# Node order for the sums of layer two, x1 kept as rows, and the scales passed through DRAM

**Profile.** How to read it: one execution, slowest core, us unless ns; L and a number is a source line. 1 busy time by engine, 2 the same in 40 slices (tenths; PEclk the granted TensorE clock), 3 DMA queues, 4 the chain that set the end, 5 groups by cost and what they waited for, 6 DMA issues and landing times. The chain is left out here.

```text
span 2621.8 us, 26301 instructions
## 1 busy us (share of the span) xinstructions
PE 2537.4 (97%) x8370; PEld 1530.6 (58%) x8370; DVE 1732.7 (66%) x1910; ACT 1424.1 (54%) x1618; POOL 1963.9 (75%) x1636
## 2 busy tenths in 40 slices
PE   6999999999999999999999999999999999999977
PEld 3555655565666566656666566665655655666434
DVE  4776776577657766675667566675566665666766
ACT  4666675567556655674546544466444465444223
POOL 4777698679878888698878978778778788786122
PEclk8999999999999999999999999999999999999998
DMA  9999999889989997999889889897898977887995
GB/s 276 260 255 263 237 239 246 199 187 227 268 196 227 242 247 191 225 248 227 212 237 207 216 203 239 221 223 184 208 248 208 238 186 201 218 220 179 305 254 117
DMA packets 495025, 588.82 MB, mean 225 GB/s; under 512 B 18340, under 2 KB 453544, under 8 KB 494888
## 3 DMA queue, kind: packets, MB, share of 16 engines
q10 hardware_dynamic: 243040, 315.59, 47.8%
q1 hardware_dynamic: 251848, 271.55, 43.0%
HBM read 548.80 MB, written 38.27 MB: 224 GB/s over the span
## 5 line engine op out<-in xcount | busy, mean ns | idle before, releaser
L1046 DVE TENSOR_TENSOR sq_all<-lg,sq_all 128x1024 f32<-128x1024 f32 x512 | 624.0, 1219 | 706.3 <-ACT lg L661 706.3
L881 PE MATMUL lg<-q_sb,k_sb 128*128 128x512 f32 x3072 | 946.6, 443 | 24.0 <-DVE sq_all L1046 23.3
L900 PE MATMUL acc<-sq_all,m_sb 128*128 128x512 f32 x2048 | 968.2, 595 | 0.0
L1039 DVE STREAM_TRANSPOSE adjT<-nat 128x1024 f32<-128x1024 f32 x784 | 942.6, 1225 | 35.4 <-DMA nat<-in_adj 31.0
L661 ACT ACTIVATE lg<-lg,small 128x1024 f32<-128x1024 f32 x512 | 554.6, 1083 | 587.2 <-PE lg L881 572.5
L881 PEld LDWEIGHTS lg<-q_sb,k_sb 128*128 128x128 f32 x3072 | 580.7, 190 | 318.6 <-issue 177.7
L482 POOL TENSOR_TENSOR degp<-degp,adjT 128x512 f32<-128x512 f32 x496 | 636.2, 1283 | 63.2 <-DVE adjT L1039 22.0
L488 POOL TENSOR_TENSOR adj_lo<-adjT,adj_hi 128x1024 fp32r<-128x1024 f32 x214 | 507.0, 2375 | 216.8 <-ACT adj_hi L668 216.3
L484 POOL TENSOR_TENSOR degp<-degp,adjT 128x512 f32<-128x512 f32 x496 | 636.0, 1282 | 38.9
L657 ACT ACTIVATE sq_all<-adjT 128x1024 f32<-128x1024 f32 x512 | 538.0, 1051 | 103.6 <-DVE adjT L1039 90.8
L900 PEld LDWEIGHTS acc<-sq_all,m_sb 128*128 128x128 f32 x2048 | 385.6, 190 | 292.2 <-issue 255.2
(11 more groups left out here) (110 smaller groups left out, 751.8 us busy)
## 6 DMA issues: line engine op xcount, KB each, us to landing
nat<-in_adj SPq DMA_DIRECT2D x392, 512.0 KB, 7.7
nat<-in_adj ACTq DMA_DIRECT2D x392, 512.0 KB, 10.1
k_sb<-k_split ACTq DMA_DIRECT2D x56, 1024.0 KB, 10.9
m_sb<-messages ACTq DMA_DIRECT2D x56, 512.0 KB, 11.7
y_s<-y_split SPq DMA_DIRECT2D x21, 512.0 KB, 12.8
k_split<-k_sb SPq DMA_DIRECT2D x8, 1024.0 KB, 8.5
q_split<-sT SPq DMA_DIRECT2D x14, 512.0 KB, 10.2
q_sb<-q_split ACTq DMA_DIRECT2D x14, 512.0 KB, 11.4
```

What stands on the lines that cost most here:

```text
L881: last = nc.tensor.matmul(lg[g % 2][:, bank(slot)], k_sb[j % 2][:, kp, tile_at(2 * t.v + slot)], q_sb[:, qp, bank(h)], start=(kp == 0 and ...
L900: last = nc.tensor.matmul(acc[:, bank(h)], m_sb[j % 2][:, tile_at(2 * t.v + slot)], sq[g % SQR][:, bank(slot)], start=(at in (0, V) and sl ...
L1039: nc.vector.transpose(adjT[t.n % RING][:, :].rearrange("p (k c s) -> p k c s", k=2, s=BLK), nat[ch.buf][:, :, 2 * t.v * BLK:(2 * t.v + 2) ...
L1046: nc.vector.tensor_tensor(sq[g % SQR][:, :], lg[g % 2][:, :], sq[g % SQR][:, :], ALU.mult).then_inc(gated, 1)
```

**Starting point.**

| | before |
|---|---|
| median of 3 runs | 2618.43 us (2614.45 to 2621.06) |
| the profiled execution, own time | 2623.92 us |
| its span in the profile | 2621.8 us |
| TensorE busy | 2537.4 us (97%) |
| GpSimd busy | 1963.9 us (75%) |
| VectorE busy | 1732.7 us (66%) |
| ScalarE busy | 1424.1 us (54%) |
| moved by DMA | 588.82 MB, 495025 packets, mean 225 GB/s |
| mean granted clock of TensorE | 0.988 |

**Reference program.**

```python
# layer one (adj is also the recency prior, so the gate has adj * adj)
messages = x @ W_msg + b_msg
probs = sigmoid((messages @ W_q) @ (messages @ W_k).T / sqrt(128) + gate_bias)
aggregated = (probs * adj * adj) @ messages
updated = relu(concatenate([x, aggregated], axis=1) @ W_upd + b_upd)
out = (updated - mean) * rsqrt(var + 1e-5) * ln_gamma + ln_beta
x1 = layernorm(x + out)
# layer two
a_hat = adj + eye
d_inv_sqrt = rsqrt(sum(a_hat, axis=-1))
h = (a_hat * d_inv_sqrt[:, None] * d_inv_sqrt[None, :]) @ x1
result = layernorm(x1 + relu(h @ W1 + b1))
```

**Patch.** The hop sums are added into sT in node order, and the transposed y is permuted when it is added instead. In z_rows one matmul takes every eighth node of a block, so partition m holds nodes 8m to 8m+7 of the block, and the output and x1 of one partition are 4 KB in one piece in DRAM. x1 is written to DRAM as rows of 512 B, in four DMAs from SyncE's queue instead of one from ScalarE's. The scales are needed in the new order too: after each range they are written to DRAM (four DMAs of 4 B pieces), and read back once in the new order after the last range (32 B pieces), into space that the update's weights have left. The output store of a block is one DMA of 4 KB pieces instead of four of 512 B pieces. The diff leaves out only declarations, semaphore names and the copies of the calls in the step loop.

```diff
--- before.py
+++ after.py
@@ -35,10 +35,10 @@
 EXTRA = 1
 
 MID = dict(cols=-20, beta=-16, evac0=-3, deg=0, evac1=1, deg_rd=1, upd=3, rows=3, rows_rd=4, relu=5, stat1=7, inv1=8,
-           norm1a=12, norm1b=13, gamma=14, affine=16, stat2=18, inv2=18, norm2a=21, norm2b=22, ya=23, yb=24, x1=24,
+           norm1a=12, norm1b=13, gamma=14, affine=16, stat2=18, inv2=18, norm2a=21, norm2b=22, ya=23, yb=24, x1=27, scales=16, scales_in=20,
            yhi=25, ylo=25, keep=27, yt0=26, yadd0=27, yt1=28, yadd1=29)
 LAST = dict(MID, upd=2, rows=2, rows_rd=3, relu=3, stat1=4, norm1a=4, norm1b=4, gamma=5, affine=5, stat2=7,
-            ya=7, yb=7, norm2a=8, norm2b=8, x1=8, yt0=10, yadd0=11, yt1=10, yadd1=11)
+            ya=7, yb=7, norm2a=8, norm2b=8, x1=10, scales=7, scales_in=10, yt0=10, yadd0=11, yt1=10, yadd1=11)
 HALVES = (range(KT // 2), range(KT // 2, KT))
 FIN = dict(res=0, z=1, scale=2, bias=2, stat=3, inv=3, norm=5, out=5)
 PRO = dict(xt=0, xt_rd=1, mt=1, mt_rd=2, m=2, m_rd=3, qhi=3, qlo=4, k=4, khi=5, klo=5, keep=6)
@@ -234,6 +235,7 @@
         y_rows = agg_col[:, :]
         f_res, f_t = ([t[:, :] for t in two] for two in (m_sb, (degp, rows_sb)))
         f_o = f_t
+        dinv_n = w_ut[:, 0:NC * KT]
 
         acc = ctx.enter_context(nc.psum_tensor("acc", [P, CW], F32))
         hop_ps = ctx.enter_context(nc.psum_tensor("hop_ps", [P, CW], F32))
@@ -276,6 +278,9 @@
         def by_slot(t):
             return t.rearrange("p (k d) -> p k d", k=KT)
 
+        def by_node(t, k):
+            return t.rearrange("p (m k) -> p k m", k=KT)[:, k, :]
+
         def bank(b):
             return slice(b * RB, (b + 1) * RB)
 
@@ -345,11 +350,9 @@
             return max(t.hop for t in gates[rg * RANGE:(rg + 1) * RANGE] if t.col == c)
 
         def store_half(eng, half):
-            for a in range(A):
-                first = (NC - 1) * CW + a * (CW // A) + half * (CW // A // 2)
-                dst = out[first:first + CW // A // 2, :].rearrange("(k r) d -> r k d", r=BLK)
-                src = by_slot(f_o[1][a * BLK:(a + 1) * BLK, :])[:, half * KT // 2:(half + 1) * KT // 2, :]
-                eng.dma_start(dst, src).then_inc(out_done[1], DMA)
+            part = slice(half * KT // 2, (half + 1) * KT // 2)
+            dst = out[(NC - 1) * CW:NC * CW, :].rearrange("(m k) d -> m k d", k=KT)[:, part, :]
+            eng.dma_start(dst, by_slot(f_o[1])[:, part, :]).then_inc(out_done[1], DMA)
 
         def load_extra(eng, parts):
             eng.wait_ge(agg_done, GATES)
@@ -390,25 +393,42 @@
 
             def load_cols(c):
                 sp.wait_ge(xT_kept[c % 2], DMA * (c // 2 + 1))
-                sp.wait_ge(x1_kept, DMA * c)
+                sp.wait_ge(x1_kept, A * DMA * c)
                 sp.wait_ge(y_rd, 2 * c)
                 sp.dma_start(rows_sb[:, :], xT_dram[:, col_at(c)]).then_inc(cols_in, DMA)
                 for a in range(A):
                     src = x[c * CW + a * (CW // A):c * CW + (a + 1) * (CW // A), :].rearrange("(k r) d -> r k d", r=BLK)
                     sp.dma_start(by_slot(res_sb[a * BLK:(a + 1) * BLK, :]), src).then_inc(xres_in, DMA)
 
+            def keep_scales(c):
+                sp.wait_ge(inv1, c + 1)
+                for a in range(A):
+                    dst = dn_dram[c, a * (CW // A):(a + 1) * (CW // A)].rearrange("(k r) -> r k", r=BLK)
+                    sp.dma_start(dst, dinv[a * BLK:(a + 1) * BLK, c * KT:(c + 1) * KT], allow_slow_non_contiguous=True).then_inc(dn_kept, DMA)
+
+            def load_scales():
+                sp.wait_ge(dn_kept, A * DMA * NC)
+                sp.wait_ge(upd_ps, NC)
+                sp.dma_start(dinv_n.rearrange("m (c k) -> m c k", c=NC), dn_dram.rearrange("c (m k) -> m c k", k=KT)
+                             ).then_inc(dn_in, DMA)
+
+            def keep_x1(c):
+                sp.wait_ge(x1_rd, 2 * (c + 1))
+                for a in range(A):
+                    dst = x1_dram[c * CW + a * (CW // A):c * CW + (a + 1) * (CW // A), :].rearrange("(k r) d -> r k d", r=BLK)
+                    sp.dma_start(dst, by_slot(res_sb[a * BLK:(a + 1) * BLK, :])).then_inc(x1_kept, DMA)
+
             def load_res(c):
                 if c == 0:
-                    sp.wait_ge(x1_kept, DMA * NC)
+                    sp.wait_ge(x1_kept, A * DMA * NC)
                     sp.wait_ge(agg_done, GATES)
                 sp.wait_ge(zr_rd, max(0, c - 1))
-                sp.dma_start(f_res[c % 2], x1_dram[c]).then_inc(res_in[c % 2], DMA)
+                sp.dma_start(f_res[c % 2], x1_dram[c * CW:(c + 1) * CW, :].rearrange("(m k) d -> m (k d)", k=KT)).then_inc(res_in[c % 2], DMA)
 
             def store_out(c):
                 sp.wait_ge(o_rd, c + 1)
-                for a in range(A):
-                    dst = out[c * CW + a * (CW // A):c * CW + (a + 1) * (CW // A), :].rearrange("(k r) d -> r k d", r=BLK)
-                    sp.dma_start(dst, by_slot(f_o[c % 2][a * BLK:(a + 1) * BLK, :])).then_inc(out_done[c % 2], DMA)
+                sp.dma_start(out[c * CW:(c + 1) * CW, :].rearrange("(m k) d -> m (k d)", k=KT), f_o[c % 2]
+                             ).then_inc(out_done[c % 2], DMA)
 
             load_x(0)
             load_chunk(sp, 0, (0, 1))
@@ -441,6 +461,12 @@
                     load_late()
                 if (c := at_mid("cols", step)) is not None:
                     load_cols(c)
+                if (c := at_mid("scales", step)) is not None:
+                    keep_scales(c)
+                if at_mid("scales_in", step) == NC - 1:
+                    load_scales()
+                if (c := at_mid("x1", step)) is not None:
+                    keep_x1(c)
                 if (c := at_fin("res", step)) is not None:
                     load_res(c)
                 if (c := at_fin("out", step)) is not None:
@@ -449,8 +475,8 @@
                     else:
                         sp.wait_ge(o_rd, NC)
                         store_half(sp, 0)
-            sp.wait_ge(out_done[0], A * DMA * (NC // 2))
-            sp.wait_ge(out_done[1], A * DMA * (NC // 2 + 1))
+            sp.wait_ge(out_done[0], DMA * (NC // 2))
+            sp.wait_ge(out_done[1], DMA * (NC // 2 + 1))
 
         @block.gpsimd
         def _(pool):
@@ -615,10 +641,6 @@
                 act.dma_start(q_sb[:, :, bank(h)].bitcast(F32), q_dram[:, :, rg * CW + h * RB:rg * CW + (h + 1) * RB]
                              ).then_inc(q_in[h], DMA)
 
-            def keep_x1(c):
-                act.wait_ge(x1_rd, 2 * (c + 1))
-                act.dma_start(x1_dram[c], res_sb[:, :]).then_inc(x1_kept, DMA)
-
             def keep_y(c):
                 act.wait_ge(ylo_rd, c + 1)
                 act.dma_start(yf_dram[c], y_f[2][:, :]).then_inc(y_kept, DMA)
@@ -710,13 +732,14 @@
                 nc.scalar.activation(pairs(y_s[2][:, 0, :]), units(y_rows, 1), ACT.Copy).then_inc(yhi_rd, 1)
 
             def scale_z(c):
+                act.wait_ge(dn_in, DMA)
                 act.wait_ge(z_ps, c + 1)
                 act.wait_ge(deg_ps, NC)
                 act.wait_ge(x1_rd, 2 * NC)
-                act.wait_ge(out_done[c % 2], A * DMA * (c // 2))
+                act.wait_ge(out_done[c % 2], DMA * (c // 2))
                 for k in range(KT):
                     last = nc.scalar.activation(f_t[c % 2][:, tile_at(k)], lg[c % 2][:, tile_at(k)], ACT.Copy,
-                                                scale=dinv[:, c * KT + k:c * KT + k + 1])
+                                                scale=dinv_n[:, c * KT + k:c * KT + k + 1])
                 last.then_inc(z_rd, 1)
 
             def norm3(c):
@@ -819,8 +842,6 @@
                             last_y(part)
                 if (c := at_mid("yhi", step)) is not None and c < NC - 1:
                     y_high(c)
-                if (c := at_mid("x1", step)) is not None:
-                    keep_x1(c)
                 if (c := at_mid("keep", step)) is not None and c < NC - 1:
                     keep_y(c)
                 if (c := at_fin("scale", step)) is not None and c < NC - 1:
@@ -978,7 +999,7 @@
                 for k in range(KT):
                     if c == NC - 1 and k == KT // 2:
                         last.then_inc(z_ps, 1)
-                    last = nc.tensor.matmul(lg[c % 2][:, tile_at(k)], sT[:, c * CW + k * P:c * CW + (k + 1) * P], w_1[:, :],
+                    last = nc.tensor.matmul(lg[c % 2][:, tile_at(k)], by_node(sT[:, col_at(c)], k), w_1[:, :],
                                             start=True, stop=True)
                 last.then_inc(z_ps, 1)
 
@@ -1048,8 +1069,8 @@
             def add_hop(w):
                 visit = visits[w]
                 dve.wait_ge(hop_done, visit.last_hop + 1)
-                to = half_of(sT[:, col_at(visit.block // 2)], visit.block % 2)
-                new = permuted(hop_ps[:, bank(visit.bank)], 2)
+                to = sT[:, bank(visit.block)]
+                new = hop_ps[:, bank(visit.bank)]
                 if visit.fused and visit.col == 0:
```

(17 more changed lines are left out.)

**Estimate beforehand.** The prediction took the last stage, some 180 us, as bound by TensorE behind VectorE's transposes, which wait for x1 loads. From 2618.4 us, minus 6 for output stores, plus 1 for small pieces, it forecast 2613 us, range 2603 to 2624 us.

**After the run.** The edit cost 0.64% of the run time.

| | before | after |
|---|---|---|
| median | 2621.06 us (7 runs, 2614.45 to 2629.39) | 2636.37 us (7 runs, 2628.31 to 2642.97) |
| ratio to the kernel before, 95% interval | | 1.0064 (1.0048 to 1.0080) |
| the profiled execution, own time; span | 2623.92; 2621.8 us | 2640.57; 2638.7 us |
| last matmul of the degrees (end of the gate loop) | 2421.0 us | 2420.5 us |
| from there to the end of the span | 200.8 us | 218.2 us |

The page of the kernel after: TensorE is busy 14.5 us more, and there are 9,696 more packets under 512 B, for about the same bytes.

A forecast was written before the change was run, and what follows sets the result against it.

The forecast's parts named there:

- The last stage is bound by TensorE behind VectorE behind x1 loads in a busy queue: Last stage, some 180 us: TensorE loses 15.8 us behind VectorE's transposes, which wait for x1 loads queued on SyncE's queue.
- Output in 4 KB pieces saves 4.8 us of waits and 1.3 us at the end: Last stage: four output stores before awaited x1 loads each take 1.8 for 3.0 us; four final issues become one; 6 us.
- The small pieces lie under the gate loop, and the last time is worth 1 us: x1 and scale pieces on SyncE's queue: seven of eight times under the gate loop, last before first output block; adds 1 us.
- The strided weights cost nothing: Last stage's matmul, 1.95 us a block, reads its weights with a stride of eight elements; no change expected.
- The strongest way to slower: SyncE stands behind the last small pieces, and the weights double, 2634 us: SyncE awaits small pieces' landing instead of issuing adjacency loads; strided weights double 1.95 us in eight blocks, 16 us more.
- Slower by over 0.3%: Whole kernel over 0.3% slower: chance 0.14, against 0.54 for within 0.3% and 0.32 for faster.

**Why the prediction was wrong.**

Forecast were 2613 us in a range of 2603 to 2624 us; it took 2636.37 us, 0.64% over the kernel before. The main cause is the way of the scales through DRAM. With that way alone taken out of the kernel after, the ratio falls from 1.0064 to 1.0003, 16 us of the 17 us. Half of it is one DMA transfer: the last block's 1,024 scales, written as pieces of 4 B just as the last stage starts. Adding that write alone to a kernel that otherwise made seven such writes under the gate loop took the ratio from 1.0010 to 1.0040, 7.9 us. The rest came with reading the scales back and with SyncE waiting for landings before it issued loads. With every small piece kept but those waits taken away the ratio was 1.0042, 5.8 us less than the kernel after, with intervals that overlap; SyncE's idle time in them was 4.8 us for the scales and 0.6 us for the x1 rows.

Step by step:

- *The last stage is bound by TensorE behind VectorE behind x1 loads in a busy queue.* Right. With the output pieces alone changed, VectorE's wait for x1 went from 18.1 to 10.2 us.
- *Output in 4 KB pieces saves 4.8 us of waits and 1.3 us at the end.* Right in size: 6.3 us as timed with the output pieces alone changed (0.9976), TensorE's wait behind VectorE went from 15.8 to 8.1 us, and the stretch from SyncE's last store issue to the end from 3.9 to 2.7 us. The way there, a 512 KB store that goes at 290 instead of 170 GB/s four times in front of a waited load, was not measured by itself: only three loads were waited for, the median x1 load landed 16.3 us after its issue instead of 16.7 us, and SyncE also issued a store in 0.36 instead of 1.81 us.
- *The small pieces lie under the gate loop, and the last time is worth 1 us.* This is the step that failed. The first half held: the seven writes under the gate loop came to 0.0007, within the intervals. The kernel after without any of its small pieces stood at 0.9989, so all of them cost 0.0075 or 19.7 us; 14.1 us of that is the write of the last block's scales and the read-back with the wait in front of it, and how the 3.7 us of the x1 rows divide was not measured. The only ground given for the 1 us was that no x1 is waited for yet. But for 7 us the DMA engines moved 33 GB/s on average, in a stretch where they otherwise move about 300 and where the loads in the queues stand in front of the x1 loads that follow. The first x1 load was issued 13.4 us later than before, and VectorE waited 13.5 us for it, where it had not waited at all.
- *The strided weights cost nothing.* Wrong, with a small effect. The weight load went from 192 to 335 ns, a block's matmuls from 1.95 to 3.84 us, and TensorE was busy 14.5 us more. On the clock it was 2.4 us on the kernel before, 3.4 us where the output pieces were changed too (both within the intervals), and 6.5 us in the kernel after (10 us by the medians). The rest filled waits for x1 that were there: on the kernel before those fell from 18.1 to 11.6 us.
- *The strongest way to slower: SyncE stands behind the last small pieces, and the weights double, 2634 us.* Both happened, and the time came out 2 us beside it, but by luck, as the shares were otherwise: all 16 us were laid to the weights, which brought 2.4 to 6.5 us by the ratios, while the standing and the DMA traffic of 4 B pieces had no price in it at all. Slower by over 0.3% was given a chance of 0.14.

The Trainium skill, DMA: Bandwidth & Descriptors, Rules for kernel authors, says that a transfer whose last dimension isn't contiguous is lowered to one descriptor per element. By that rule, 1,024 scales are 1,024 descriptors; the trace agrees, with 9,696 more packets under 512 B where eight such writes and a read-back in 1,024 pieces, 9,216 in all, were added. The Trainium skill, DMA: Bandwidth & Descriptors, Specifications, says that below 512 B the DMA engines do a read-modify-write; no run here shows what an engine does inside a piece, only that the seven slow microseconds times 16 engines over 1,024 pieces come to 110 ns a piece, an estimate that lays the whole hole to them, though for some 2 us of it no engine was busy. The Trainium skill, SBUF — State Buffer, Door 1: The DMA port swizzle, says that SBUF is read in lines of 16 bytes, that a stride up to four float32 is free and that going to a new line each time pays. By that rule a stride of eight float32 pays, and the trace agrees, with 335 ns for 192 ns; no other stride was tried.

**What to carry to other kernels.**

Price a DMA by its pieces as well as by its bytes, and by what shares the engines at that moment: 4 KB in 4 B pieces cost nothing measurable under a loop that another engine bounds, and 8 us at the start of a stage that lives on its loads. Read the busy share and the GB/s of each microsecond around such a transfer, on all queues, since the loads that suffer may come from another one. And look at what a queue that issues the loads of a stage waits for in it: putting the waits for landings in front of the first real use was worth 5.8 us here, at the edge of the noise. A landing on the chain that ended last is not yet idle time: of 11.2 and 13.2 us there, SyncE stood idle for 4.8 and 0.6 us.

**What the runs showed of the hardware that was not expected.**

- One transfer of 1,024 pieces of 4 B (four issues of 1 KB) held up the loads of both hardware queues: adjacency loads of 512 KB landed after 12.0 us (its own queue) and 13.6 us (ScalarE's) instead of 6.6 and 7.3 us, with 5 to 86 GB/s in seven slices. Why the other queue's loads are held too is not shown. In the kernel after the first slices of the hole were not even busy:

```profile
DMA  1278999999999999610000353545748999999999
GB/s 51 90 231 268 373 375 363 320 275 246 258 274 344 346 304 135 52 3 0 0 0 0 51 84 47 39 35 39 35 78 283 362 301 274 326 289 264 303 332 346
```

  (DMA, 2452 to 2472 us, half a microsecond a slice: busy 0 of ten for some 2 us, with four adjacency loads issued from 2460.2 us on and waiting.)
- A float32 weight load of 128 columns with a stride of eight elements took 335 ns instead of 192 ns, and the short matmuls beside it 402 instead of 275 ns.
- The same four issues of x1 rows took SyncE 2.0 us with seven writes of scales, 4.3 us with the eighth in front of them and 6.7 us in the kernel after, and the four adjacency issues behind them 5.9, 10.7 and 11.2 us. So the issuing itself grew longer where the DMA engines were held up.
- While TensorE sat idle for 12.7 us in the kernel after, its granted clock fell from 1.00 to 0.50, the 1.2 GHz level. It stood there from 2500 to 2513 us, the first 4 us of work behind the wait among them, and was at 1.00 from 2514 us on.
- 14.5 us more of busy time on the engine with 97% cost 2.4 us of time in one kernel and 6.5 us in another, neither far from the noise.
